# Residual sums of the attention on VectorE in one slot, and both x1 normalisations ahead of ScalarE's copies

## The diff under test

VectorE takes over the residual sum (GpSimd did it in slot 5) and does it in slot 6, the first half right behind the maxima, the second behind the normalisation of the heads. The statistics of the first half of x1 move ahead of VectorE's jobs of slot 6, those of the second half from slot 7 to the end of slot 6. GpSimd's powers for both halves stand at the end of slot 6. ScalarE's normalisations of x1 in slot 7 move ahead of its jobs there. In the epilogue both residual sums come after both statistics of `wo`, and both normalisations of x1 ahead of the first `xa`.

```diff
@@ ScalarE, body_of
+                    if n == 7 and body != FIRST:
+                        normalise_x1(c, 0)
+                        normalise_x1(c, 1)
                     for plan in sorted(slots[n], key=lambda plan: plan[0][1] == ("wo", 1)):
                         if plan[0][1][0] != "down":
                             item(c, plan, half, seq)
                     if body == FIRST and n in after_slot:
                         split_weight(after_slot[n])
-                    if n == 7 and body != FIRST:
-                        normalise_x1(c, 0)
-                        normalise_x1(c, 1)
@@ ScalarE, epilogue
-                if (kind, n) == ("wo", 1):
+                if (kind, n) == ("xa", 0):
                     normalise_x1(NC, 0)
+                    normalise_x1(NC, 1)
                 if kind != "down":
                     item(NC, plan)
-                if (kind, n) == ("xa", 0):
-                    normalise_x1(NC, 1)
@@ VectorE
+            def residual(c, n):
+
+                dve.wait_ge(ld_x1[n], c * 16 + 16 * (LAST + 1))
+                dve.wait_ge(taken["wo"], count(c, LAST, "wo", n))
+                V.tensor_tensor(x1[:, 2 * n:2 * n + 2, :], x1[:, 2 * n:2 * n + 2, :], zn[:, 2 * n:2 * n + 2, :],
+                                ALU.add).then_inc(x1_done, 1)
@@ VectorE, body_of
                     maxima(c, n)
+                    if n == 6 and body != FIRST:
+                        residual(c, 0)
                     if body != FIRST or n >= 2:
                         prob_low(c, n - 2)
                     if body != FIRST or n >= 3:
                         sum_parts(c, n - 3, body)
                         normalise_heads(c, n - 3, body)
+                    if n == 6 and body != FIRST:
+                        residual(c, 1)
                     flush(c)
-                    if n == 7 and body != FIRST:
-                        stats_x1(c, 1)
+                    if n == 6 and body != FIRST:
+                        stats_x1(c, 0)
                     if n == 7 and body != FINAL:
                         stats_x(c, NEXT)
...
                     if n == 6 and body != FIRST:
-                        stats_x1(c, 0)
+                        stats_x1(c, 1)
@@ VectorE, epilogue
-                if plan[0][1] == ("wo", 1):
-                    stats_x1(NC, 0)
+                if plan[0][1] == ("xa", 0):
+                    residual(NC, 1)
+                    stats_x1(NC, 1)
                 item(NC, plan)
                 if plan[0][1][0] == "up":
                     hidden_low(NC, *plan[0])
-                if plan[0][1] == ("xa", 0):
-                    stats_x1(NC, 1)
+                if plan[0][1] == ("wo", 1):
+                    residual(NC, 0)
+                    stats_x1(NC, 0)
@@ GpSimd, body_of (its residual is gone, in the epilogue too)
-                    if n == 7 and body != FIRST:
-                        power_x1(c, 1)
                     for plan in slots[n]:
                         item(c, plan, half)
                     if n == 6 and body != FIRST:
                         power_x1(c, 0)
-                    for plan in slots[n]:
-                        if plan[0][1][0] == "wo":
-                            residual(c, plan)
+                        power_x1(c, 1)
@@ GpSimd, epilogue
-                if kind == "wo":
-                    residual(NC, plan)
-                    power_x1(NC, n)
+                if (kind, n) in (("wo", 1), ("xa", 0)):
+                    power_x1(NC, int(kind == "xa"))
```

More of the change, by code:

```diff
@@ L1168, in item @@
                     power(1, 2 * n, 2, count(c, label, kind, n - 1))
[L1170 to L1176, removed]
             def power(i, t0, n, before):
```

## The program it belongs to

```
def _layernorm(x, axis=-1, eps=1e-05):
    m = jnp.mean(x, axis=axis, keepdims=True)
    v = jnp.var(x, axis=axis, keepdims=True)
    return (x - m) / jnp.sqrt(v + eps)
...
    # _L0_attn_ref: q = rope(x @ wq), k = rope(x @ wk), v = x @ wv
        scores = jnp.einsum('bhqd,bhkd->bhqk', q, k) / np.sqrt(DQK).astype(np.float32)
        scores = scores + mask[None, None, :, :]
        attn = jax.nn.softmax(scores, axis=-1)
        out = jnp.einsum('bhqk,bhkd->bhqd', attn, v)
        out = out.transpose(0, 2, 1, 3).reshape(B, S, N_HEAD * DV)
        return out @ wo
...
    # _L0_ffn_ref
        y1 = x1 @ w_up + b_up + x1 @ w_up_lora_a @ w_up_lora_b
        x2 = jax.nn.relu(y1)
        y2 = x2 @ w_down + b_down + x2 @ w_down_lora_a @ w_down_lora_b
        return y2
    x = x + _layernorm(_L0_attn_ref(_layernorm(x, axis=-1), ...), axis=-1)
    x = x + _layernorm(_L0_ffn_ref(_layernorm(x, axis=-1), ...), axis=-1)
```

## Where the time went without the edit

| | before |
|---|---|
| median of 3 runs | 886.21 us |
| the profiled execution, time / span | 882.81 us / 881.0 us |
| mean granted TensorE clock | 0.945 of full speed |
| busy: PE, DVE, ACT, POOL | 758.6 (86%), 584.8 (66%), 552.5 (63%), 467.8 (53%) us |
| a 128x512 f32 sum or product of SBUF tiles, POOL L1200, mean | 1296 ns |
| a 128x512 f32 product of a PSUM tile, DVE L1017, mean | 691 ns |
| all waits of POOL power L1182 for DVE L953 | 138.5 us in 50 |
| all waits of ACT L837 for POOL L1186 | 40.0 us in 17 |

### Its profile

The page is one execution under the profiler, slowest core; times in us unless marked ns, Lnnn a source line. Parts: engine busy times, 40 slices in busy tenths (PEclk is TensorE's granted clock), DMA queues, the critical chain, the costliest instruction groups (busy, mean ns, idle before and its releaser), DMA issues.

```text
span 881.0 us, 17859 instructions
## 1 busy us (share of the span) xinstructions
PE 758.6 (86%) x5922; PEld 667.1 (76%) x5922; DVE 584.8 (66%) x1289; ACT 552.5 (63%) x1274; POOL 467.8 (53%) x443
## 2 busy tenths in 40 slices
PE   4778699889997999789997899979998899889566
PEld 3566577678885989678786888768886788779566
DVE  5467657766777766766667667666767777675344
ACT  3475458666667676666666676766866676784232
POOL 1444324764557564764557554764647655775021
PEclk9789899989999999989999999989999999999678
DMA  6340204100240113100251103100250112200100
GB/s 206 64 118 15 67 2 92 37 13 6 47 122 9 20 25 93 36 14 6 39 121 20 21 21 88 45 14 1 40 126 16 20 26 61 44 14 13 48 1 25
DMA packets 133517, 39.63 MB, mean 45 GB/s; under 512 B 117392, under 2 KB 131616, under 8 KB 133424
## 3 DMA queue, kind: packets, MB, share of 16 engines
q1 hardware_dynamic: 133424, 38.44, 19.3%
HBM read 15.11 MB, written 4.19 MB: 22 GB/s over the span
## 4 chain that ended last, share of the span: by engine, by line
PE 46%; ACT 17%; DVE 17%; issue 10%; POOL 5%; DMA 2%; SPq 2%; ACTq 0%; DVEq 0%; POOLq 0%
PE ring L578 32%; PE ps_s L541 6%; ACT turned L796 5%; ACT prob L770 4%; ACT turned L795 3%; DVE nmax L898 3%; PE ps_t L551 3%; ACT scratch L837 3%; DVE st L943 3%; DVE qrot L1017 2%; POOL rstd L1182 2%; DVE p_l L902 2%; POOL qrot L1200 1%; DMA kall<-kall 1%; SPq L337 1%
## 5 line engine op out<-in xcount | busy, mean ns | idle before, releaser
L1157 POOL TENSOR_TENSOR turned<-turned,cs 128x512 f32<-128x512 f32 x160 | 205.0, 1289 | 160.0 <-ACT turned L796 159.6
L770 ACT ACTIVATE prob<-ps_s,nmax 128x128 f32<-128x128 f32 x512 | 145.9, 369 | 96.9 <-DVE nmax L898 96.9
L1017 DVE TENSOR_TENSOR qrot<-ring,cs 128x512 f32<-128x512 f32 x128 | 88.4, 691 | 124.0 <-ACT turned L796 123.7
L795 ACT ACTIVATE turned<-ring 64x512 f32<-64x512 f32 x160 | 95.0, 594 | 95.2 <-PE ring L578 84.6
L541 PE MATMUL ps_s<-kall,qrot 128*128 128x128 f32 x1024 | 146.0, 287 | 0.0
L541 PEld LDWEIGHTS ps_s<-kall,qrot 128*128 128x128 f32 x1024 | 130.1, 197 | 0.6
L578 PE MATMUL ring<-xt_h,wq_h 128*128 128x512 f32 x256 | 110.4, 431 | 6.7 <-DVE xt_l L1037 4.0
L1182 POOL TENSOR_TENSOR rstd<-vareps,minus_half 128x2 f32<-128x2 f32 (+1 forms) x56 | 41.9, 752 | 138.5 <-DVE vareps L953 138.5
L1162 POOL TENSOR_TENSOR x_l<-scratch,x_h 128x512 fp32r<-128x512 f32 x56 | 72.1, 1292 | 65.6 <-DVE x_h L1049 65.6
L578 PE MATMUL ring<-xt_l,wq_h 128*128 128x512 f32 x256 | 103.8, 406 | 0.0
L578 PE MATMUL ring<-xt_h,wq_l 128*128 128x512 f32 x256 | 103.4, 404 | 0.0
(11 more groups left out here) (113 smaller groups left out, 1730.8 us busy)
## 6 DMA issues: line engine op xcount, KB each, us to landing
kall<-kall SPq DMA_DIRECT2D x160, 64.0 KB, 2.3
vwin<-vnat SPq DMA_DIRECT2D x144, 38.2 KB, 2.0
xa<-in_L_attn_x SPq DMA_DIRECT2D x8, 512.0 KB, 4.1
scratch<-in_L_attn_x SPq DMA_DIRECT2D x16, 256.0 KB, 3.3
out<-scratch SPq DMA_DIRECT2D x16, 256.0 KB, 2.1
scratch<-in_L_attn_wq SPq DMA_DIRECT2D x4, 512.0 KB, 4.6
oall<-oall SPq DMA_DIRECT2D x14, 128.0 KB, 2.4
cs<-in_tables SPq DMA_DIRECT2D x2, 512.0 KB, 6.9
```

What stands on the lines that cost most here:

```text
L770: e = nc.scalar.activation(prob[:, n % 2, k, :], ps_s[n % 2][:, k, :], ACT.Exp, bias=nmax[:, n % 2, k:k + 1])
L795: nc.scalar.activation(turned[0:64, n % 2, :], ps[64:128, :], ACT.Copy)
L1017: V.tensor_tensor(rotated(n), in_blocks(tile, ring[bank][:, :]), in_blocks(tile, cs[:, (half + label) % 2, 0, :]), ALU.mult).then_inc(take ...
L1157: G.tensor_tensor(turned[:, n % 2, :], turned[:, n % 2, :], cs[:, (half + label) % 2, 1, :], ALU.mult).then_inc(sin_done, 1)
```

## A guess before measuring

TensorE was taken to bound the kernel, stopping long only at two gaps per chunk. Seven times +0.3 us, less 0.3 us in the epilogue, was put at +1.8 us: 888.0 us, range 879.0 to 892.0.

## On the chip

Run time went down by 1.2%.

The changed kernel takes 876.39 us (median of 8 runs, 874.59 to 880.97) against 886.98 us before (8 runs, 884.23 to 890.9): a ratio of 0.9883, 95% interval 0.9855 to 0.9911, so about 10.4 us faster (the medians differ by 10.6). The profiled execution after took 878.92 us, the one before 882.81 us. The two profiles therefore show a smaller difference than the medians do: that of before is one of its lowest runs.

What follows compares the result with a forecast made beforehand.

Steps and rivals of the forecast that it cites:

- The first gap grows to about 4.4 us: TensorE ahead of slot 8's scores: the rotation ends near 375.4 instead of 373.8, so the wait grows from 2.9 us.
- their removal buys nothing at slot 8: GpSimd's two residual sums, 2.50 us a chunk, end before the rotation's other waits, so removing them gains nothing there.
- The up-projection comes 0 to 0.6 us later: First up-projection of a chunk: VectorE's `ot_l`, which starts it, was to come 0 to 0.6 us later.
- The second gap absorbs the delay and shrinks to 1.8 us: TensorE's wait ahead of the first up-projection, 2.85 us before, was to take up the later start and shrink to 1.8 us.
- the strongest other way: Behind the second gap the clock stays high; the 3 us at 0.50 shrink by 1.3 us a chunk, about 879 us.
- ScalarE waits no more for the second normalisation: ScalarE has both normalisations before its copies, but no longer waits for the second; no size given.
- Seven times the same: The 7 chunks carrying the attention's second half were each counted at +0.3 us.
- The epilogue: nearly alike: In the epilogue both orders come out nearly alike, counted as 0.3 us less.

## Review

### Why the prediction was wrong

I forecast 888.0 us (879 to 892) and measured 876.4. Two gaps of TensorE recur below: the first is its wait ahead of slot 8's scores, for a rotation on GpSimd; the second its wait ahead of the first up-projection of a chunk, for VectorE's `ot_l`. "Start" times are counted from the output projection in slot 5 of the third chunk of the loop.

**The main cause.** The change starts the up-projection about 1 us earlier in most chunks, and it moves a wait of TensorE from a place where the engine cannot catch up to one where it can, so that the clock is kept. The earlier start needs the residual sums off GpSimd, beside which VectorE had waited: with the sums alone moved, the up-projection came 0.5 us earlier and the kernel took 883.2 us; with the rest of the change but the sums left on GpSimd, it came no earlier, and the kernel took 884.4 us. Before, TensorE stood still for 2.85 us ahead of the first up-projection and then ran at a granted clock of 0.50, and from there to the next output projection a chunk took about 1.5 us longer than with 1.00. After, that gap is 1.56 us and the clock behind it 1.00. That is the third chunk; the profile of before kept the clock in three of seven chunks, that of the changed kernel in six. With TensorE merely kept busy in this gap, and nothing else changed, the kernel before took 881.7 us instead of 886.8, although in the last chunk the filling cost 2.4 us; the same filling ahead of slot 8 gave 888.3 us. With one power put back behind a rotation, the changed kernel had a 2.23 us gap and the 0.50 clock again and took 886.8 us. The Trainium skill, "TensorE: Matmul & The Clock Gate", "Part 1: The HAM clock gate", says that the throttled clock is the default and that the engine's activity releases it; by that rule work without use is worth having, and the run with the filling agrees.

**The share of each.** From output projection to up-projection, the profile of the changed kernel has 3.9 us less in sum: 0.9 to 1.0 us less in six chunks, 1.8 us more in the last. Most of the remaining 6.5 us of the 10.4 I put down to the clock. Two kernels bear this out. The one with the sums alone moved took nearly the same time as the changed one up to the up-projections (182.2 against 181.9 us in sum) and is 6.8 us slower, with 5.3 us more from there to the next output projections (415.8 against 410.5 us, six chunks). The one with TensorE kept busy in the second gap has the starts of before and gains 5.2 us, its overrun included. The two profiles of before and after do not show 6.5 us by themselves: the profiled execution of before is one of its lowest, and the same sums differ by 2.1 us (412.6 against 410.5). The exact split stays an estimate.

**"The first gap grows to about 4.4 us": right in kind, too large.** It grew to 3.45 us. GpSimd's power for the second half of x1, which the change puts ahead of the rotation, was to wait for VectorE until 15.3 us after the output projection, and its value came at 14.5 (370.58 less 356.07). I carried over VectorE's durations from the trace of before, and two of them held waiting: a 0.43 us product took 1.24 us beside GpSimd's sums, a 0.17 us instruction 0.73 us. Taking the sums from GpSimd gave this back. I had also written that their removal buys nothing at slot 8; with the sums alone moved, slot 8's scores started at 15.55 us instead of 16.06. The Trainium skill, "SBUF — State Buffer", section "Who interferes with whom", says that a VectorE instruction with two SBUF inputs contends with a GpSimd one that reads SBUF, for ports that are locked exclusively; the product agrees, at 1.24 and 1.25 us with GpSimd's sums beside it and 0.43 without.

**"The up-projection comes 0 to 0.6 us later": wrong in sign, and the second step that failed.** It comes 0.97 us earlier. It hangs on GpSimd's sine product of the query tile q(3,0), which starts at 19.52 instead of 20.49 us; in the third chunk of all eight kernels the up-projection follows that product by 6.41 to 6.45 us. The step was wrong because VectorE's waiting beside GpSimd's sums was carried over: with the sums put back on GpSimd and the rest of the change kept, the up-projection started at 26.96 us instead of 26.92, which is within what I forecast, and with them on VectorE at 25.95. Maxima, exponentials, normalisations and copies all came that 1 us sooner.

**"The second gap absorbs the delay and shrinks to 1.8 us", with no term for the clock behind it: the failed step that cost most.** The gap shrank to 1.56 us, and the clock behind it was 1.00, which the sum of the forecast put at nothing. I had named the kept clock as the strongest other way, at 879 us, with 1.00 around a 1.33 us gap in the same chunk as its sign, and still laid the forecast on the other. Even that way was too high, as it kept the later start of the up-projection.

**"ScalarE waits no more for the second normalisation": true and of no use.** With the normalisations put back behind the copies the kernel took 871.7 us: ahead of the copies they delay the product that everything hangs on, by 0.4 us in most chunks and by 1.9 us in the last (17.5 to 19.45 us, where no power for a next x holds GpSimd back; there the up-projection came 1.0 us later by it).

**"Seven times the same": wrong.** The last chunk has no statistics of a next x, its second gap was 0.56 us before, and it lost 1.8 us in the changed kernel. Nor was the clock low behind every second gap: in the profile of before it was 1.00 behind gaps of 2.83 and 2.84 us in the second and sixth chunk.

**The epilogue: nearly alike, as said, but 0.25 us longer where I took off 0.3.** From its output projection to its up-projection 15.12 us instead of 14.55, and from there to the end 32.95 instead of 33.27.

### What to carry to other kernels

Two waits of the same length on the engine that bounds the kernel can have very different prices: ask of each whether the engine meets another wait soon behind it (then both the wait and the slow clock behind it are absorbed) or a long stretch of its own work (then the clock is paid too). Where the wait has to be somewhere, put it ahead of the former; a small instruction moved in another engine's queue is enough, and it can undo the gain as easily. And take an instruction's duration from a place where the other engine is quiet before laying out a new order with it: a busy time can hold a wait that the change removes.

### What the runs showed of the hardware

- VectorE is held up until a GpSimd instruction ends even in tiny operations: a `TENSOR_SCALAR` on 128x2 elements took 0.17 us alone, and 0.57, 0.73 and 1.26 us with a GpSimd instruction on two 128x512 tiles beside it, ending within 0.03 us of that one.
- In the third chunk, the granted clock was 0.50 behind gaps of TensorE of 2.83 to 2.85 us ahead of the up-projection (three kernels) and of 2.23 us (the kernel with the moved power), and 1.00 behind gaps of 0.49 to 1.56 us (four kernels). The length alone does not decide: in the kernel before it was 1.00 behind gaps of 2.83 and 2.84 us in two other chunks, and with the order alone changed 0.50 behind gaps of 1.87 and 1.81 us in the first and the last.
- Executions of the kernel before differ by up to 1% (882.6 to 890.4 us). How much of this is the clock I have not shown. The profile of the kernel with TensorE kept busy ahead of slot 8, whose starts are as before within 0.1 us, has 415.6 against 412.6 us from the up-projections to the next output projections (six chunks).
- The stretch across the turn of the loop takes between 73.8 and 77.7 us. TensorE stands still in it for 2.2 to 3.7 us, of which 1.0 to 2.8 us for a DMA. The two kernels whose clock stayed at 1.00 through the whole stretch took 73.8 us, and the three with the longest low clock in it (about 6.7 us at 0.50) 77.1 to 77.7. Open: what sets the length of the standstill.
